# Patch embedding in three f32r passes over parts split on chip, in a small vision transformer

**Profile.** How to read it: one execution, slowest core, us unless ns; L and a number is a source line. 1 busy time by engine, 2 the same in 40 slices (tenths; PEclk the granted TensorE clock), 3 DMA queues, 4 the chain that set the end, 5 groups by cost and what they waited for, 6 DMA issues and landing times.

```text
span 211.4 us, 4313 instructions
## 1 busy us (share of the span) xinstructions
PE 198.9 (94%) x1648; PEld 175.8 (83%) x1648; DVE 137.4 (65%) x294; ACT 101.9 (48%) x353; POOL 94.4 (45%) x82
## 2 busy tenths in 40 slices
PE   7999899999998999988999998699999999999992
PEld 2777576699887888766889998588999999999992
DVE  0048799730156677878586687971699999548643
ACT  0252300055786655677875246266855655555300
POOL 0248187689032333355431314700458954864700
PEclk9999999999999999999999997999999999999999
DMA  6999980000000000852100399910029876000003
GB/s 202 368 372 369 318 299 1 0 2 3 0 5 0 0 3 0 266 176 70 40 3 0 95 312 363 378 48 0 2 36 364 313 248 237 3 0 0 3 0 115
DMA packets 14812, 26.50 MB, mean 125 GB/s; under 512 B 654, under 2 KB 10789, under 8 KB 14699
## 3 DMA queue, kind: packets, MB, share of 16 engines
q1 hardware_dynamic: 14096, 24.68, 34.1%
q10 hardware_dynamic: 392, 0.92, 1.3%
q0 software_dynamic: 304, 0.64, 1.0%
HBM read 25.62 MB, written 0.61 MB: 124 GB/s over the span
## 4 chain that ended last, share of the span: by engine, by line
PE 65%; DVE 15%; ACT 10%; DMA 5%; issue 2%; SPq 2%; DVEq 0%; ACTq 0%
PE bank L1112 14%; PE bank L879 12%; PE bank L1128 11%; ACT e_sb L428 7%; PE bank L967 7%; DMA w_raw<-wv 5%; PE bank L1139 4%; PE bank L856 3%; PE bank L1004 3%; PE bank L948 3%; DVE w_hi L568 3%; DVE p_sb L724 2%; PE bank L935 2%; DVE v_sb L590 1%; PE bank L1015 1%
## 5 line engine op out<-in xcount | busy, mean ns | idle before, releaser
L377 POOL TENSOR_TENSOR w_lo<-w,w_hi 128x1024 fp32r<-128x1024 f32 x16 | 38.7, 2441 | 29.2 <-ACT w_hi L481 29.2
L428 ACT ACTIVATE e_sb<-bank,neg_max 111x111 f32<-111x111 f32 (+1 forms) x96 | 31.7, 352 | 16.0 <-DVE neg_max L615 15.0
L344 POOL TENSOR_TENSOR e_sb<-e_sb,row_inv 111x444 f32<-111x444 f32 (+1 forms) x24 | 20.1, 844 | 39.1 <-DVE row_inv L634 39.1
L1112 PE MATMUL bank<-xe_sb,w 128*128 128x93 f32 x256 | 29.8, 275 | 0.0
L1112 PEld LDWEIGHTS bank<-xe_sb,w 128*128 128x128 f32 x256 | 29.2, 192 | 0.0
L781 DVE CAST hidden_hi<-hidden_sb 128x372 fp32r<-128x372 f32 x16 | 17.0, 1063 | 8.4 <-ACT hidden_sb L525 8.3
L879 PE MATMUL bank<-lnT_hi,w_hi 128*128 128x296 f32 x64 | 20.7, 324 | 1.2 <-DVE qT_sb L648 1.1
L525 ACT ACTIVATE hidden_sb<-bank,b_sb 128x93 f32<-128x93 f32 x64 | 16.4, 340 | 10.8 <-PE bank L1112 10.8
L428 ACT ACTIVATION_READ_ACCUMULATOR e_sb<-bank,neg_max 111x1 f32 (+1 forms) x96 | 20.7, 215 | 0.0
L481 ACT ACTIVATE w_hi<-w 128x1024 fp32r<-128x1024 f32 x16 | 16.0, 1050 | 9.4 <-PE bank L1128 9.4
L879 PE MATMUL bank<-lnT_hi,wqk_lo 128*128 128x296 f32 x64 | 19.1, 299 | 0.0
(11 more groups left out here) (128 smaller groups left out, 483.6 us busy)
## 6 DMA issues: line engine op xcount, KB each, us to landing
w<-w SPq DMA_DIRECT2D x16, 1024.0 KB, 7.4
patches_sb<-patches SPq DMA_DIRECT2D x4, 384.0 KB, 7.5
w_raw<-wv SPq DMA_DIRECT2D x1, 1024.0 KB, 11.6
w_raw<-wq SPq DMA_DIRECT2D x1, 1024.0 KB, 14.6
w_raw<-wk SPq DMA_DIRECT2D x1, 1024.0 KB, 16.5
wo_sb<-wo SPq DMA_DIRECT2D x1, 1024.0 KB, 18.9
wT_sb<-wT ACTq DMA_DIRECT2D x2, 384.0 KB, 4.8
b_sb<-b SPq DMA_DIRECT2D x1, 744.0 KB
```

What stands on the lines that cost most here:

```text
L344: pool.tensor_tensor(e, e, row_inv[0:n, g % 2, b, :].unsqueeze(2).to_broadcast([n, 4, n]), ALU.mult).then_inc(norm_ready, 1)
L377: pool.tensor_tensor(w2_lo[e][:, cs, :], w2_sb[e][:, cs, :], w2_hi[e % 2][:, cs, :].bitcast(f32), ALU.subtract).then_inc(w2_lo_ready, 1)
L428: act.activation(e_sb[0:n, g % 2, b, j, 0:n], score_bank(g, b)[0:n, j * W3:j * W3 + n], ACT.Exp, bias=neg_max[0:n, g % 2, b, j:j + 1], acc ...
L1112: last = mm(bank[UP_BANKS[q]][:, k * CAP:(k + 1) * CAP], w1_sb[e][:, c, hc * 128:(hc + 1) * 128], xe_sb[:, c, e, :], start=c == 0, stop=c ...
```

**Old kernel.**

- time, median of 3: 214.39 us (213.28 to 214.47)
- span of the profiled execution: 211.4 us
- PE busy: 198.9 us (94%)
- DVE busy: 137.4 us (65%)
- ACT busy: 101.9 us (48%)
- POOL busy: 94.4 us (45%)

**Computes.**

```python
proj = jnp.einsum('bnk,dk->bnd', patches, W) + b            # 768 -> 256
h = jnp.concatenate([cls, proj], axis=1) + pos_embedding    # 16 x 37 x 256
h = h + attn(_layernorm(h), Wq, bq, Wk, bk, Wv, bv, Wo, bo) # 16 heads of 64
h = h + ffn(_layernorm(h), router_w, router_b, w1, b1, w2, b2)  # top 2 of 8 experts, capacity 93
```

**Modification.**

- The patches and their weights are split on chip: ScalarE copies a patch tile to f32r (`patches_hi`), VectorE (tiles 0 and 1) or GpSimd (tiles 2 to 4) subtracts it from the f32 tile (`patches_lo`); VectorE does both for the weights. Each product is then high x high, low x high and high x low, 18 f32r matmuls a tile instead of 6 in f32. The high passes of tile t+1 stand ahead of the low passes of tile t.
- The 39 position rows are sent twice, at rows 0 and 64 (zeros between): the first copy is cut to its high part, the second to the low rest, and the selection matrix has its ones twice, so one f32r matmul adds both.
- `wv` is loaded ahead of patch tile 4, and ScalarE takes the high part of tile t+3 ahead of its copy of tile t.
- VectorE casts the four V pieces ahead of its layer norm of tile 3 instead of tile 2. The pieces are ordered by half, and Q and K start when the low pieces of their first half are there; the last early unit waits for all.

```diff
--- before.py
+++ after.py
@@ -1,26 +1,3 @@
 from contextlib import ExitStack
 
 import concourse.bass as bass
@@ -43,6 +20,8 @@
 SLOTS = EXPERTS * CAP
 HALF_SLOTS = SLOTS // 2
 EMB_ROWS = SEQ + 2
+EMB_LOW = 64
+EMB_STACK = EMB_LOW + EMB_ROWS
 TILES = [(s, min(128, TOKENS - s)) for s in range(0, TOKENS, 128)]
 NT = len(TILES)
 PER = 3
@@ -144,8 +123,15 @@
         const_sb = sb("const_sb", [128, C_END], f32)
         maskL = sb("maskL", [128, W3], bf16)
         maskR = sb("maskR", [128, 4, W3], bf16)
-        emb_sb = sb("emb_sb", [EMB_ROWS, D], f32)
-        sel_sb = sb("sel_sb", [EMB_ROWS, TOKENS], f32)
+        patches_hi = sb("patches_hi", [128, NT, PC, 128], f32r, r_qk)
+        patches_lo = sb("patches_lo", [128, NT, PC, 128], f32r, r_qk + 4 * NT * PC * 128)
+        wT_hi = sb("wT_hi", [128, PC, D], f32r, r_v)
+        wT_lo = sb("wT_lo", [128, PC, D], f32r, r_v + 4 * PC * D)
+        emb_sb = sb("emb_sb", [EMB_STACK, D], f32, r_v + 8 * PC * D)
+        emb_hi = sb("emb_hi", [EMB_STACK, D], f32r, r_v + 8 * PC * D + 4 * D)
+        emb_parts = sb("emb_parts", [EMB_STACK, D], f32r, r_v + 8 * PC * D + 8 * D)
+        sel_raw = sb("sel_raw", [EMB_STACK, TOKENS], f32, r_v + 8 * PC * D + 12 * D)
+        sel_sb = sb("sel_sb", [EMB_STACK, TOKENS], f32r, r_v + 8 * PC * D + 12 * D + 4 * TOKENS)
         bqk_sb = sb("bqk_sb", [128, 2, PAIRS], f32)
         rw_sb = sb("rw_sb", [128, DC, EXPERTS], f32)
         rb_sb = sb("rb_sb", [1, EXPERTS], f32)
@@ -196,6 +182,7 @@
         w_in = [sem(f"w_in{i}") for i in range(3)]
         expert_in = [sem(f"expert_in{e}") for e in range(EXPERTS)]
         out_sent = sem("out_sent")
+        patch_lo_ready = [sem(f"patch_lo_ready{t}") for t in range(NT)]
 
         (patch_mm, ln_T, v_mm, qk_mm, scores_mm, e_T, pv_mm, wo_mm, router_mm, count_mm, dispatch_mm, gate_mm,
          gate_T, p_T, up_mm, down_mm, combine_mm, y_final) = sems(
@@ -219,6 +206,8 @@
             "gate_lo_ready xe1_ready slot_gate_hi_ready slot_gate_ready hidden_hi_ready hidden_ready "
             "y_biased y_hi_ready y_ready out_ready")
 
+        wT_hi_ready, wT_lo_ready, patch_hi_ready, emb_hi_ready, emb_ready, sel_ready = sems(
+            "wT_hi_ready wT_lo_ready patch_hi_ready emb_hi_ready emb_ready sel_ready")
         zero_ready, w_lo_ready, hb_ready, norm_ready, x_hi_ready, x_lo_ready, upto_ready, w2_hi_ready, w2_lo_ready, wo_lo_ready = sems(
             "zero_ready w_lo_ready hb_ready norm_ready x_hi_ready x_lo_ready upto_ready w2_hi_ready w2_lo_ready wo_lo_ready")
 
@@ -255,7 +244,10 @@
         assert EARLY + len(LATE_AT) == len(QK_UNITS) and len(LATE_PLACES) == len(AT)
         WO_STEP = NG - 2
 
-        W_PIECES = [(i, c, half) for i in (2, 0, 1) for c in range(DC) for half in range(2)]
+        W_PIECES = [(i, c, half) for of in ((2,), (0, 1)) for half in range(2) for i in of for c in range(DC)]
+        QK0_PIECES = 8
+
+        POOL_LOW = (2, 3, 4)
         V_PIECES = 4
         WO_PIECES = 4
 
@@ -272,12 +264,17 @@
             for i in range(2):
                 cs = slice(i * PC // 2, (i + 1) * PC // 2)
                 sp.dma_start(patches_sb[:, 0, cs, :], patches[:, 0, cs, :]).then_inc(patch0_in[i], 16)
+            def load_w(i, w):
+                sp.dma_start(w_raw[:, i, :, :], w.rearrange("(c p) n -> p c n", p=128)).then_inc(w_in[i], 16)
+
             for t in range(1, NT):
                 sp.dma_start(patches_sb[:, t, :, :], patches[:, t, :, :]).then_inc(patches_in[t], 16)
                 if t == 1:
                     sp.dma_start(const_sb[:, :], consts).then_inc(const_in, 16)
-            for i, w in ((2, wv), (0, wq), (1, wk)):
-                sp.dma_start(w_raw[:, i, :, :], w.rearrange("(c p) n -> p c n", p=128)).then_inc(w_in[i], 16)
+                elif t == 3:
+                    load_w(2, wv)
+            load_w(0, wq)
+            load_w(1, wk)
             sp.dma_start(wo_sb[:, :, :], wo.rearrange("(c p) n -> p c n", p=128)).then_inc(wo_in, 16)
 
             def load_expert(e):
@@ -317,6 +314,11 @@
             pool.dma_start(rb_sb[:, :], rb.unsqueeze(0)).then_inc(router_in, 16)
             pool.dma_start(b1_sb[:, :, :], b1).then_inc(b1_in, 16)
 
+            for t in POOL_LOW:
+                pool.wait_ge(patch_hi_ready, t + 2)
+                pool.tensor_tensor(patches_lo[:, t, :, :], patches_sb[:, t, :, :], patches_hi[:, t, :, :].bitcast(f32),
+                                   ALU.subtract).then_inc(patch_lo_ready[t], 1)
+
             for k, (i, c, half) in enumerate(W_PIECES):
                 cols = slice(half * 512, (half + 1) * 512)
                 pool.wait_ge(w_hi_ready, k + 1)
@@ -383,7 +385,7 @@
                 cs = slice(i * PC // 2, (i + 1) * PC // 2)
                 act.dma_start(wT_sb[:, cs, :], wT[:, cs, :]).then_inc(wT_in[i], 16)
             act.dma_start(emb_sb[:, :], emb).then_inc(emb_in, 16)
-            act.dma_start(sel_sb[:, :], emb_sel).then_inc(emb_in, 16)
+            act.dma_start(sel_raw[:, :], emb_sel).then_inc(emb_in, 16)
 
             def std_of(i):
                 n = TILES[i % NT][1]
@@ -400,8 +402,28 @@
                     act.activation(lnT_sb[:, :, s:s + n], src, ACT.Copy).then_inc(lnT_ready, 1)
 
 
+            def high_patches(t):
+                if t:
+                    act.wait_ge(patches_in[t], 16)
+                    act.activation(patches_hi[:, t, :, :], patches_sb[:, t, :, :], ACT.Copy).then_inc(patch_hi_ready, 1)
+                else:
+                    for i in range(2):
+                        cs = slice(i * PC // 2, (i + 1) * PC // 2)
+                        act.wait_ge(patch0_in[i], 16)
+                        act.activation(patches_hi[:, 0, cs, :], patches_sb[:, 0, cs, :], ACT.Copy)\
+                           .then_inc(patch_hi_ready, 1)
+
+            high_patches(0)
+            high_patches(1)
+            act.wait_ge(emb_in, 32)
+            act.activation(emb_hi[:, :], emb_sb[:, :], ACT.Copy).then_inc(emb_hi_ready, 1)
+            act.activation(emb_parts[0:EMB_LOW, :], emb_sb[0:EMB_LOW, :], ACT.Copy).then_inc(emb_ready, 1)
+            act.activation(sel_sb[:, :], sel_raw[:, :], ACT.Copy).then_inc(sel_ready, 1)
+            high_patches(2)
             act.wait_ge(const_in, 16)
             for t, (s, n) in enumerate(TILES):
+                if t + 3 < NT:
+                    high_patches(t + 3)
                 act.wait_ge(patch_mm, t + 1)
                 act.activation(h_sb[0:n, t, :], bank[EMBED_BANKS[t]][0:n, 0:D], ACT.Copy).then_inc(h_ready, 1)
                 std_of(t)
@@ -569,8 +591,29 @@
 
             dve.memset(zeros_bf[:, :], 0.0).then_inc(zeros_ready, 1)
 
+            for i in range(2):
+                cs = slice(i * PC // 2, (i + 1) * PC // 2)
+                dve.wait_ge(wT_in[i], 16)
+                dve.tensor_copy(wT_hi[:, cs, :], wT_sb[:, cs, :]).then_inc(wT_hi_ready, 1)
+            for i in range(2):
+                cs = slice(i * PC // 2, (i + 1) * PC // 2)
+                dve.wait_ge(patch_hi_ready, i + 1)
+                dve.tensor_tensor(patches_lo[:, 0, cs, :], patches_sb[:, 0, cs, :], patches_hi[:, 0, cs, :].bitcast(f32),
+                                  ALU.subtract).then_inc(patch_lo_ready[0], 1)
+            for i in range(2):
+                cs = slice(i * PC // 2, (i + 1) * PC // 2)
+                dve.wait_ge(wT_hi_ready, i + 1)
+                dve.tensor_tensor(wT_lo[:, cs, :], wT_sb[:, cs, :], wT_hi[:, cs, :].bitcast(f32), ALU.subtract)\
+                   .then_inc(wT_lo_ready, 1)
+            dve.wait_ge(emb_hi_ready, 1)
+            dve.tensor_tensor(emb_parts[EMB_LOW:EMB_STACK, :], emb_sb[EMB_LOW:EMB_STACK, :],
+                              emb_hi[EMB_LOW:EMB_STACK, :].bitcast(f32), ALU.subtract).then_inc(emb_ready, 1)
+            dve.wait_ge(patch_hi_ready, 3)
+            dve.tensor_tensor(patches_lo[:, 1, :, :], patches_sb[:, 1, :, :], patches_hi[:, 1, :, :].bitcast(f32),
+                              ALU.subtract).then_inc(patch_lo_ready[1], 1)
+
             for t in range(NT):
-                if t == 2:
+                if t == 3:
                     for k in range(V_PIECES):
                         weight_high(k)
                 dve.wait_ge(h_ready, t + 1)
@@ -810,19 +853,34 @@
         def _(pe):
             mm = pe.matmul
 
-            def embed(t):
+            def embed_high(t):
                 s, n = TILES[t]
                 dst = bank[EMBED_BANKS[t]][0:n, 0:D]
-                if t:
-                    pe.wait_ge(patches_in[t], 16)
                 for c in range(PC):
                     if t == 0 and c % (PC // 2) == 0:
-                        pe.wait_ge(patch0_in[c // (PC // 2)], 16)
-                        pe.wait_ge(wT_in[c // (PC // 2)], 16)
-                    mm(dst, patches_sb[:, t, c, 0:n], wT_sb[:, c, :], start=c == 0, stop=False)
+                        pe.wait_ge(patch_hi_ready, c // (PC // 2) + 1)
+                        pe.wait_ge(wT_hi_ready, c // (PC // 2) + 1)
+                    elif c == 0:
```

(51 more changed lines are left out.)

**Outcome.** New time over old: 1.154, so slower.

The kernel after the change takes 247.76 us (median of 4, 246.03 to 247.89) against 214.43 us before (213.28 to 215.42). The ratio is 1.154, 95% interval 1.149 to 1.158: 33.3 us slower, where 2.6 us were forecast.

The account below looks back on a forecast made before the run. TensorE was taken to bound the kernel before up to V; after the change, a chain from tile 4's late landing starts V at about 27.5 us, 3 us later, less 0.4 us slack: 214.4 + 2.6 = 217.0 us, range 214.0 to 219.6 us.

Parts of the forecast that it names:

- What bounds the kernel: Until the first V matmul at 24.49 us TensorE binds, 3.4 to 3.5 us per f32 tile; behind it, nearly gapless.
- TensorE's saving: On the patch tiles before V: 19 f32r matmuls make 2.3 us a tile, 5.5 to 6 us less over five tiles.
- what the larger position arrays cost: In the loads before V: with the larger position arrays, tile 4 lands behind wv at about 16.6 us instead of 16.05 us.
- The forecast chain: Before V: tile 4 16.6 us, tile 1 17.5 us, tiles 1 and 2 end 21.8 us, casts 3.6 us, tile 3 2.4 us.
- the 0.4 us of slack: In the sum for the whole kernel: some slack may give back 0.4 us of V's 3 us later start.
- The clock: Ahead of V: a long TensorE idle could lower its clock and add a microsecond or two.
- Load order as the reason: Before V: tile 4 lands behind wv, ScalarE waits for it ahead of copying tile 1; V starts about 3 us later.
- GpSimd as a queue of its own: Before V: three low tiles at about 2.0 us each, free at about 19.3 us, V pieces end at 24.7 us at best.
- expected gain: Before V: TensorE time falls by 5.5 to 6 us over five tiles; GpSimd's V pieces alone use up the gain.

**Why the prediction was wrong.**

The main cause of the measured 33.3 us is the row count of the two position arrays. Stacking the rows at 0 and 64 made them 103 rows high, and a transfer of 103 rows ran over a single DMA engine. The selection matrix, issued at 2.24 us, landed at 38.15 us, and ScalarE, which had to cut it ahead of everything else, held the other engines for 25 to 27 us. With 112 rows the same kernel took 218.3 us; with 106 rows, on two engines, 237.3 us; and the kernel before with nothing changed but 103 instead of 39 rows took 243.7 us against 214.5 us.

Point by point:

- **What bounds the kernel.** The forecast said that TensorE runs nearly gapless behind the first V matmul, so that what moves its start moves the end. This held for the bulk: V started 31.4 us later, and the profiled span grew by 34.7 us. The other 3.3 us are a slower clock in the V stage (19.3 us from the first V matmul to the first of Q and K, 17.5 us before) and 1.4 us in the routing stage (between attention and the experts), which the forecast left out. The other half of the statement, that TensorE bounds the kernel before up to V, did not hold. The chain of waits before, in order of time, has these two pieces there:

```profile
4.47 11.55 DMA w_raw<-wv
16.05 3.57 DVE w_hi L568 x4
```

  Behind them follow two tiles of layer norm on VectorE and ScalarE, and TensorE waited 0.6 us for VectorE's normalisation of tile 3 just ahead of V. No matmul over the patches is on that chain, so there was nothing to gain from them alone.
- **TensorE's saving.** The forecast put an f32r matmul of 256 columns at 0.12 us. Six take 0.72 us where the clock is full (chain of the kernel after), so this size was right; six took 1.28 us where the clock was at half. None of the saving reached the end.
- **The step that failed: what the larger position arrays cost.** The forecast let them delay what lands behind them, tile 4 above all, by about 0.6 us, which is their bytes at the full rate. It put no term on when they land themselves. That term is 27.9 us: landing at 38.15 us with 103 rows, at 10.23 us with 112. The row count was in the diff, and the rate of one engine can be seen only in the traces behind the change: 24 to 27 GB/s with 103 rows, 47 to 59 GB/s with 106 rows on two engines, while full loads ran at 300 to 415 GB/s. The page of the kernel before had a hint, 392 packets in ScalarE's queue: beside the 334 rows they leave 58, which is 2 x 16 for the weights and 2 x 13 for 39 rows, so already those rows did not use all engines.
- **The forecast chain without that fault.** It gave V at 27.5 us and 217.0 us in all; its own terms (casts from 21.8 us, 3.6 us of casts, 2.4 us for tile 3) add up to 27.8 us. With 112 rows the chain ran as it was told: tile 4 was copied at 16.80 us (forecast: landed at 16.6 us), the casts started at 21.77 us, and V at 28.07 us, 2.7 us behind the casts' end. That execution took 217.76 us, and its span is 4.6 us longer than that of the profiled execution of the kernel before, where 2.6 us were forecast. The 2.0 us between the two are V's start, 0.6 us later than forecast, the 0.4 us of slack that was allowed and did not show, and 1.0 us for the clock, which the forecast named but left out of its sum. That tile 4's wait came out as the last is in part luck: a wait of VectorE that the forecast did not have ended within 0.1 us of it. All four executions with 112 rows, 217.8 to 222.1 us, lie over the forecast.
- **The clock.** With 112 rows TensorE had stood still for about 5 us ahead of V, the granted clock was 0.57 of full speed from 28 to 32 us, and the first 12 V matmuls took 4.33 us, 0.36 us each instead of 0.24 us, 1.5 us more. The V stage as a whole was 1.0 us longer than before.
- **Load order as the reason.** The forecast blamed tile 4 landing behind wv. In the order of the change this wait does stand on the critical chain with 112 rows, but taking it away gains nothing. With tile 4 put ahead of wv again, ScalarE copied tile 1 1.2 us earlier, but V started later, at 30.1 us, and the time was 221.8 us instead of 218.3 us. GpSimd's three subtractions then ran back to back from 14.5 to 19.9 us, and VectorE's normalisation of tile 0 stood from 15.9 to 20.1 us. With the subtractions made by VectorE itself V started at 27.2 us, and the kernel took 216.6 us. The forecast counted GpSimd as a queue of its own (free at 19.3 us, measured 19.6 to 19.9 us), and not as something that stops VectorE.
- **Where the rest of the expected gain went.** Even with 16 engines and the subtractions on VectorE the change is 1.0% slower than the kernel before (interval 0.6 to 1.3%). TensorE is done with the patches at 22.5 us and stands still until 27.0 us: VectorE's four casts (20.86 to 24.4 us) and its normalisation of tile 3 follow each other. The work taken off TensorE was not the last thing to end. The casts started at 16.05 us before, as soon as wv had landed. Behind the layer norm of tile 2, where the change puts them, they start at 20.86 us, and 21.77 us with GpSimd's subtractions. That is 4.8 to 5.7 us later, of which the one tile fewer behind them gives back 2.1 us: V 2.7 and 3.6 us later than before. Leaving the casts where they were was not tried.

So 29.4 of the 33.3 us are the single engine, shown by the run with 112 rows. The remaining 3.9 us show in the trace of that run, whose span is 4.6 us longer than that of the kernel before: 3.6 us are V's start at 28.07 instead of 24.49 us, and 1.0 us is the V stage at the lower clock. That GpSimd's subtractions hold up VectorE was shown by moving them with tile 4 ahead of wv; with the order of the change it was read only from a normalisation of 2.10 us instead of 0.41 us, and the subtractions on VectorE were not tried in that order.

**What to carry to other kernels.**

Look at the partition count of every transfer in a diff, not only at its bytes: the same arrays landed 28 us later in 103 rows than in 112, nine of them zeros. Pad small arrays to a multiple of 16 rows (112 did it here), and read the tail of the GB/s row, where a steady sixteenth or eighth of the full rate gives the number of engines at work. Before work is taken off a busy engine, write down which other chain ends next ahead of the same point, and count an engine that shares a path with another as a wait for it.

**What was unexpected in the hardware.**

- 103 rows moved at 24 to 27 GB/s once the other loads were through, 106 rows at 47 to 59 GB/s. The instruction that issues the 103-row selection matrix stood 5.68 us on ScalarE's queue (5.81 us in the kernel before with 103 rows), against 0.24 us with 106 rows and 0.79 us with 112; ScalarE loaded its table only behind it, at 7.96 us instead of 2.98 us with 112 rows. Why the issue was held so long is not shown.
- Loads of 128 rows that were issued behind it suffered as well: the output weights took 28.3 us from issue to landing, 18.9 us before and 20.6 us with 112 rows. They, too, have a share on the one engine.
- VectorE's normalisation of 128x256 took 4.16 us beside three GpSimd subtractions without a gap between them, 0.41 us alone. The Trainium skill, "SBUF — State Buffer", section "SBUF: two separate sides", calls the port pair of VectorE and GpSimd an exclusive lock, which one instruction holds to its end; 0.41 us against 4.16 us agrees that VectorE waits, and here it waited through the ends of two GpSimd instructions, as its own ended at 20.09 us, behind the last of the three.
- The same happens in the routing stage (between the output projection and the experts) of every kernel here, the one before included. An instruction of VectorE that takes 0.93 us elsewhere stood 5.15 us before and 6.05 us after, beside two GpSimd subtractions of expert weights without a gap. Where it stood 4.8 to 5.3 us, the time from the last matmul of the output projection to the first of the experts was 19.3 us; where it stood 6.05 us, 20.7 to 20.8 us. The traces of the kernel before, of its version with 103 rows and of those with 106 and 112 rows in the order of the change are of the first kind, that of the kernel after and the two with tile 4 ahead of wv of the second. About as much lies between shorter and longer executions of one kernel; that this is its cause is not shown, as each kernel has one trace. In the kernel after:

```profile
164.05 6.05 DVE L767 TENSOR_TENSOR p_sb<-const_sb,slot 128x744 fp32r<-128x744 f32 x1
...
164.66 4.66 POOL L379 TENSOR_TENSOR w_lo<-w,w_hi 128x1024 fp32r<-128x1024 f32 x2
```

- TensorE's clock was granted at half, 1.2 GHz, during its wait for the selection matrix and up to about 44 us, was full again, and had fallen to half once more when V started, behind 4.3 us without a matmul. A V matmul of 512 columns took 0.43 us of pace there, 0.23 us at full clock. In the kernel after the first 12 V matmuls took 5.12 us.
